# Epsilon as a third group of the variance's aggregation, in an eight-core transformer-layer kernel

## The edit

`bn_stats` writes six numbers for each tile. The buffer is widened to nine: a third group (count, mean, count times variance) that VectorE sets once at the start to count 0, mean 0 and 128 times epsilon. `bn_aggr` folds all three groups, so its variance comes out with epsilon added. The six additions of epsilon on VectorE, with their semaphores, are gone, and GpSimd's power reads the second column of `bn_aggr`'s result. Each `bn_stats` also waits for the third group to be written. For n = 0 the addition stays on GpSimd.

```diff
--- before.py
+++ after.py
@@ -90,9 +90,9 @@
         var0 = sb("var0", [P, TILES])
         dg = sb("dg", [P, TILES, P])
 
-        bst = sb("bst", [P, 4, TILES, 6])
+        bst = sb("bst", [P, 4, TILES, 9])
         mv = sb("mv", [P, 4, TILES, 2])
-        veps = sb("veps", [P, 4, TILES])
+        veps0 = sb("veps0", [P, TILES])
         rstd = sb("rstd", [P, 4, TILES])
         neg_half = sb("neg_half", [P, TILES])
         x1, x2, x4 = (sb(f"x{i}", [P, TILES, D]) for i in (1, 2, 4))
@@ -151,8 +151,8 @@
         r_mean, r_xc, r_var, r_qu, r_q, r_dg, x1_copied, x2_copied, x3_copied = (
             sem(f"r_{n}") for n in ("mean", "xc", "var", "qu", "q", "dg", "x1_copied", "x2_copied", "x3_copied"))
 
-        raw_st, stats, veps_ok, rstd_ok = ([sem(f"{n}{i}") for i in range(4)]
-                                           for n in ("raw_st", "stats", "veps_ok", "rstd_ok"))
+        raw_st, stats, rstd_ok = ([sem(f"{n}{i}") for i in range(4)] for n in ("raw_st", "stats", "rstd_ok"))
+        zero_bst, eps_ok, veps0_ok = (sem(n) for n in ("zero_bst", "eps_ok", "veps0_ok"))
         x_ok = [sem(f"x_ok{i}") for i in range(5)]
 
         w_sum, w_tot, w_mean, w_scale, w_round, w_clip, w_int, w_ok1, w_ok2 = (
@@ -303,11 +303,13 @@
                 one = slice(t, t + 1)
                 if n == 0:
                     gp.wait_ge(r_var, t + 1)
-                    nc.gpsimd.tensor_scalar(veps[:, 0, one], var0[:, one], EPS, None, ALU.add).then_inc(veps_ok[0], 1)
+                    nc.gpsimd.tensor_scalar(veps0[:, one], var0[:, one], EPS, None, ALU.add).then_inc(veps0_ok, 1)
+                    gp.wait_ge(veps0_ok, t + 1)
+                else:
+                    gp.wait_ge(stats[n], t + 1)
+                guarded = mv[:, n, t, 1:2] if n else veps0[:, one]
                 gp.wait_ge(half_ok, 1)
-                gp.wait_ge(veps_ok[n], t + 1)
-                nc.gpsimd.tensor_tensor(rstd[:, n, one], veps[:, n, one], neg_half[:, one], ALU.pow
-                                        ).then_inc(rstd_ok[n], 1)
+                nc.gpsimd.tensor_tensor(rstd[:, n, one], guarded, neg_half[:, one], ALU.pow).then_inc(rstd_ok[n], 1)
 
             def clip_w2():
 
@@ -641,6 +643,9 @@
         def _(dve):
             nc.vector.memset(warm[:], 0.0).then_inc(warm_ok, 1)
             nc.vector.memset(scratch[:], 0.0).then_inc(scratch_ok, 1)
+            nc.vector.memset(bst[:], 0.0).then_inc(zero_bst, 1)
+            dve.wait_ge(zero_bst, 1)
+            nc.vector.memset(bst[:, :, :, 8:9], D * EPS).then_inc(eps_ok, 1)
 
             def rotate_k0():
 
@@ -680,17 +685,13 @@
             def raw_statistics(n, t):
 
                 dve.wait_ge(x_ok[n], t + 1)
-                nc.vector.bn_stats(bst[:, n, t], source(n, t)).then_inc(raw_st[n], 1)
+                dve.wait_ge(eps_ok, 1)
+                nc.vector.bn_stats(bst[:, n, t, 0:6], source(n, t)).then_inc(raw_st[n], 1)
 
             def statistics(n, t):
 
                 dve.wait_ge(raw_st[n], t + 1)
                 nc.vector.bn_aggr(mv[:, n, t], bst[:, n, t]).then_inc(stats[n], 1)
-
-            def guard_variance(n, t):
-
-                dve.wait_ge(stats[n], t + 1)
-                nc.vector.tensor_scalar(veps[:, n, t:t + 1], mv[:, n, t, 1:2], EPS, None, ALU.add).then_inc(veps_ok[n], 1)
 
             def weight_mean(i):
 
@@ -861,7 +862,6 @@
             scale_w(0)
             centre_x(0)
             weight_mean(1)
-            guard_variance(1, 0)
             scale_w(1)
             apply_state(1, 1)
             measure_x(0)
@@ -871,7 +871,6 @@
             raw_statistics(1, 1)
             statistics(1, 1)
             centre_x(1)
-            guard_variance(1, 1)
             measure_x(1)
             step_x(1)
             quantise_x(1)
@@ -887,13 +886,11 @@
             add_ternary(0)
             raw_statistics(2, 0)
             statistics(2, 0)
-            guard_variance(2, 0)
             round_g1()
             normalise2(0)
             add_ternary(1)
             raw_statistics(2, 1)
             statistics(2, 1)
-            guard_variance(2, 1)
             keep_x2(0)
             keep_x2(1)
             normalise2(1)
@@ -906,14 +903,12 @@
             evacuate_pt(1, 1)
             raw_statistics(3, 0)
             statistics(3, 0)
-            guard_variance(3, 0)
             invert_weights(1)
             divide_values(1)
             normalise3(0)
             keep_x3(0)
             raw_statistics(3, 1)
             statistics(3, 1)
-            guard_variance(3, 1)
             normalise3(1)
             evacuate_xm1()
             keep_x3(1)
```

## The program it belongs to

```python
def _layernorm(x, axis=-1, eps=1e-05):
    m = jnp.mean(x, axis=axis, keepdims=True)
    v = jnp.var(x, axis=axis, keepdims=True)
    return (x - m) / jnp.sqrt(v + eps)

x = x + _L0_xattn_ref(_layernorm(x, axis=-1), ctx_1024, ctx_1024)
x = x + _L0_ffn_ref(_layernorm(x, axis=-1), L0_ffn_w1, L0_ffn_w2)
x = x + _L1_xattn_ref(_layernorm(x, axis=-1), ctx_1024, ctx_1024, ...)
x = x + _L1_ffn_ref(_layernorm(x, axis=-1), L1_ffn_W_exp, ...)
```

## Baseline

| what | value |
|---|---|
| time, median of 2 runs | 44.17 us (44.07 to 44.27) |
| profiled execution, its own time | 44.08 us |
| its span, slowest core (all: 41.6 to 42.4) | 42.4 us |
| TensorE (PE) busy | 37.7 us, 89%, 333 instructions |
| VectorE (DVE) busy | 29.3 us, 69%, 85 instructions |
| ScalarE (ACT) busy | 28.2 us, 67%, 69 instructions |
| GpSimd (POOL) busy | 28.8 us, 68%, 50 instructions |
| chain that ended last | PE 63%, DVE 18%, ACT 8%, issue 3% |
| VectorE's wait for the first load | 2.8 us |

### Profiler output for the unedited kernel

One profiled execution on the slowest core, in us unless ns is written; L12 is line 12 of the kernel. 1 busy time (PEld: TensorE's weight loads), 2 busy tenths in 40 slices (PEclk: granted clock), 3 DMA queues, 4 the chain that ended last, 5 costly groups with the idle time before them and its releaser, 6 DMA issues.

```text
span 42.4 us, 1014 instructions; the slowest of 8 cores (41.6 to 42.4 us)
## 1 busy us (share of the span) xinstructions
PE 37.7 (89%) x333; PEld 26.4 (62%) x333; DVE 29.3 (69%) x85; ACT 28.2 (67%) x69; POOL 28.8 (68%) x50
## 2 busy tenths in 40 slices
PE   0999999999999998978999999999999996799800
PEld 0332784379778582746997356557978975589600
DVE  0004995897789899999779699999779885340410
ACT  2910795595199978988999937969669384729000
POOL 4973997988981998899974999999998502300000
PEclk9999999999999999999999999999999999999999
DMA  0187969999889950000000000000000000000021
GB/s 0 12 306 130 100 212 309 271 296 347 238 291 274 345 221 8 0 0 0 23 0 0 0 8 8 0 0 0 15 0 0 0 0 0 0 0 0 0 75 49
DMA packets 1883, 3.74 MB, mean 88 GB/s; under 512 B 211, under 2 KB 982, under 8 KB 1878
## 3 DMA queue, kind: packets, MB, share of 16 engines
q1 hardware_dynamic: 1878, 3.69, 30.2%
HBM read 3.55 MB, written 0.13 MB: 87 GB/s over the span
## 4 chain that ended last, share of the span: by engine, by line
PE 63%; DVE 18%; ACT 8%; issue 3%; POOLq 1%; DVEq 0%
PE psum L928 10%; PE psum L950 9%; PE psum L935 9%; PE psum L1039 6%; PE psum L1054 5%; PE psum L1169 4%; PE psum L1067 3%; DVE amax L748 3%; ACT L486 3%; PE psum L943 3%; PE psum L1161 3%; DVE rden L820 2%; ACT ke L453 2%; PE psum L1025 2%; PE psum L1119 2%
## 5 line engine op out<-in xcount | busy, mean ns | idle before, releaser
L309 POOL TENSOR_TENSOR rstd<-veps,neg_half 128x1 f32<-128x1 f32 x8 | 4.5, 568 | 3.5 <-DVE veps L693 3.1
L928 PE MATMUL psum<-warm 128*128 128x512 bf16 (+1 forms) x13 | 5.0, 544 | 1.0 <-DVE warm L642 1.0
L950 PEld LDWEIGHTS psum<-pr,dg 128*128 128x128 f32 x32 | 4.0, 191 | 1.1 <-issue 0.7
L486 ACT ACT_TABLE_LOAD x3 | 3.8, 1283 | 0.8 <-PEq L1334 0.8
L950 PE MATMUL psum<-pr,dg 128*128 128x128 f32 x32 | 4.1, 278 | 0.0
L935 PE MATMUL psum<-kv,prefix 128*128 128x512 f32 x8 | 4.0, 624 | 0.0
L928 PEld LDWEIGHTS psum<-warm 128*128 128x128 bf16 x13 | 1.7, 141 | 2.8 <-issue 1.6
L583 ACT ACTIVATE gt<-psum,b_up 128x128 f32<-128x128 f32 x8 | 2.3, 370 | 1.6 <-PE psum L1161 1.6
L328 POOL TENSOR_TENSOR gup<-tree_pack_s,gup 128x32 f32<-128x32 f32 (+4 forms) x5 | 2.9, 570 | 0.4
L672 DVE TENSOR_TENSOR pr<-psum,q 128x512 f32<-128x512 f32 x4 | 2.8, 692 | 0.4 <-PE psum L935 0.2
L343 POOL TENSOR_TENSOR gdn<-tree_pack_s,gdn 128x32 f32<-128x32 f32 (+4 forms) x5 | 2.7, 547 | 0.3
(11 more groups left out here) (138 smaller groups left out, 99.9 us busy)
## 6 DMA issues: line engine op xcount, KB each, us to landing
tree_pack_s<-all_dram SPq DMA_DIRECT2D x1, 1016.0 KB, 9.0
w_pack_s<-all_dram SPq DMA_DIRECT2D x2, 256.0 KB, 6.2
diag_pack_s<-all_dram SPq DMA_DIRECT2D x1, 512.0 KB, 10.0
up_pack_s<-all_dram SPq DMA_DIRECT2D x1, 268.0 KB, 9.3
dn_pack_s<-all_dram SPq DMA_DIRECT2D x1, 260.0 KB, 6.8
k_pack_s<-all_dram SPq DMA_DIRECT2D x1, 256.0 KB, 3.0
ctx_pack_s<-all_dram SPq DMA_DIRECT2D x1, 196.0 KB, 6.8
attn_pack_s<-all_dram SPq DMA_DIRECT2D x1, 193.0 KB, 6.9
```

The lines of the kernel that those rows point to most:

```text
L309: nc.gpsimd.tensor_tensor(rstd[:, n, one], veps[:, n, one], neg_half[:, one], ALU.pow).then_inc(rstd_ok[n], 1)
L486: nc.scalar.activation(scratch[:, 1:2], scratch[:, 0:1], function)
L928: nc.tensor.matmul(bank[b][:, 0:columns], warm[:].broadcast_to([P, P]), warm[:].broadcast_to([P, columns]), start=True, stop=True)
L950: last = nc.tensor.matmul(retained[t][:, 0:D], dg[:, t], pr0[:, t, d], start=False, stop=(d == HD - 1))
```

## Measured

The edit saved 0.52% of the run time.

The changed kernel takes 44.0 us (median of 43 runs; 44.2 for 42 runs of the kernel before). The ratio is 0.9948, 95% interval 0.9929 to 0.9967: faster by 0.23 us, where 0.16 was forecast. The forecast range, 43.80 to 44.22 us, held it. The medians are over all runs, while every ratio in this document compares only the fast runs of the two kernels.

The account below looks back on a forecast made before the run. TensorE was busy 37.7 of 42.4 us and held 63% of the last-ending chain. Gains 0.04 + 0.19 less waits 0.05 and aggregation 0.02 gave 0.16 us off 44.17: 44.01 us, between 43.80 and 44.22.

Parts of the forecast that it names:

- The serial addition: Last normalisation, second token tile: reading the aggregation's result directly starts GpSimd's power 0.19 us earlier, all reaching the end.
- The waits: One more semaphore wait per statistic, and the power meeting a satisfied wait behind the last-coming one: 0.05 us cost on the chain.
- The aggregation of nine numbers for six: VectorE's aggregation, 0.18 us for 128x6, is mostly fixed cost; reading nine numbers costs 0.01 us at each of two places.
- the prediction's slower case: Aggregation grows by group from 0.18 to 0.27 us, added waits cost 0.07 us each time; kernel at 44.26 us.
- The first of the three `bn_stats` normalisations (n = 1): Addition shows 0.06 us on the chain, overlapping the subtraction before it; some 0.04 us come free before the reduction.
- The two additions of the next normalisation (n = 2): The chain there runs through ScalarE's table load and packed TensorE work, so removing these two additions gives nothing.
- The two new memsets: At the start on VectorE, they run while it waits 2.8 us for the first load, and cost nothing.

## Afterwards

### Why the prediction was nearly right, and which terms it mis-sized

**The main cause.** The gain lies in the passage from the last `bn_stats` to the last transpose, for the second token tile in the last normalisation. From the start of that `bn_stats` to the start of the last output addition the kernel took 5.14 to 5.15 us on all eight cores before and 4.90 to 4.91 us after: 0.24 us less, against 0.23 us by the ratio of the times (0.9948 of 44.2 us). GpSimd's power, which turns the variance into the reciprocal deviation, started 0.85 us after that `bn_stats` before and 0.61 us after, which is the same 0.24 us. Two things shortened the passage: an addition of epsilon that stood in it is gone (0.174 us, the longer aggregation already taken off), and GpSimd's wait for VectorE's result now travels with the power instead of standing ahead of it (0.064 us). With the change made for this one normalisation the kernel took 43.92 us (ratio 0.9945, 0.9907 to 0.9984) and this stretch was 4.91 us; with the change made for the two earlier ones alone it took 44.21 us (ratio 1.000, 0.9964 to 1.0036) and the stretch stayed 5.14 to 5.15 us.

**How the 0.24 us divides** (medians over the cores; the stretch is the one just named, from the last `bn_stats` to the last output addition; "order" is that of GpSimd's two waits ahead of its power):

| kernel | stretch, us | TensorE idle before the last transpose, us |
|---|---|---|
| before | 5.145 | 0.25 |
| before, order swapped | 5.081 | 0.19 |
| epsilon folded in, old order | 4.971 | 0.08 |
| the change (both) | 4.907 | 0.01 |

The addition, less the longer aggregation, is worth 0.174 us and the order 0.064 us, whichever of the two is taken first. The kernel with epsilon folded in for all three normalisations and that with it folded in for the last alone, both in the old order, have the same stretch.

**The serial addition, forecast at 0.19 us: right.** The prediction read that the addition stands between the aggregation and GpSimd's power and that all of it reaches the end. Alone it gave 0.174 us, which is about the 0.19 less the 0.014 us by which the aggregation grew.

**The waits, forecast as a cost of 0.05 us: wrong in sign, the main miss.** The prediction said that the power would now meet a satisfied wait behind the one that comes last, and that every `bn_stats` would pay for one more wait. The traces show something else: the wait named first goes with the power and the one named second is an instruction of its own that GpSimd's sequencer gets through beforehand. Before, the separate one was the one that came last: it took 0.02 us, followed by 0.07 us of issue, in front of the power. After, it is the wait for the constant -0.5, through at 32.8 us for a power that starts at 35.68. The hand-over, from the end of VectorE's result to the start of the power, fell from 0.14 to 0.08 us (medians over the cores). With the two waits of the kernel before swapped and nothing else, it fell to 0.08 us as well, and the stretch by 0.064 us. The row `35.68 0.02 POOLq L308` in the chain of the kernel before already named the wait that stood alone, and its line was the second of the two. The prediction had that row and counted its 0.02 and 0.07 us as there before, but did not take them off after the change; it charged 0.05 us for waits, an amount that no row showed. The extra wait of `bn_stats` cost nothing that shows: from the start of the operation ahead of the last one to its own start it is 0.23 us before (34.71 to 34.94) and 0.22 us after (34.85 to 35.07), though the added wait has a row of its own, 21 ns in front of each of the six.

**The aggregation of nine numbers for six, forecast as a cost of 0.01 us at each of two places: right.** Its median went from 182 to 196 ns, 0.014 us for the third group, far from the 0.09 us by which the prediction's slower case had it grow:

```profile
L688 DVE BATCH_NORM_AGGREGATE mv<-bst x6: 181/182/183, 11.2 to 35.3; 128x2 f32<-128x6 f32 x6
```

```profile
L694 DVE BATCH_NORM_AGGREGATE mv<-bst x6: 194/196/197, 11.4 to 35.4; 128x2 f32<-128x9 f32 x6
```

**The first of the three `bn_stats` normalisations (n = 1), forecast as a gain of 0.04 us: nothing came.** The chain of the kernel before gave 0.06 us to the addition between the subtraction of the mean and the reduction to the largest value, and the prediction took most of it for a gain. After the change the same passage, on the same core:

```profile
14.15 0.30 DVE L689 BATCH_NORM_STATS2 bst<-psum 128x6 f32<-128x128 f32 x1
14.48 0.20 DVE L694 BATCH_NORM_AGGREGATE mv<-bst 128x2 f32<-128x9 f32 x1
14.71 0.36 DVE L716 TENSOR_SCALAR psum<-psum,mv 128x128 f32<-128x128 f32 x1
15.11 0.29 DVE L722 TENSOR_REDUCE amax<-psum 128x1 f32<-128x128 f32 x1
```

The reduction starts 15.11 - 14.71 = 0.40 us after the subtraction. In the kernel before:

```profile
14.21 0.30 DVE L683 BATCH_NORM_STATS2 bst<-psum 128x6 f32<-128x128 f32 x1
14.54 0.18 DVE L688 BATCH_NORM_AGGREGATE mv<-bst 128x2 f32<-128x6 f32 x1
14.76 0.36 DVE L715 TENSOR_SCALAR psum<-psum,mv 128x128 f32<-128x128 f32 x1
15.03 0.15 DVE L693 TENSOR_SCALAR veps<-mv 128x1 f32<-128x1 f32 x1
15.15 0.29 DVE L721 TENSOR_REDUCE amax<-psum 128x1 f32<-128x128 f32 x1
```

There it was 15.15 - 14.76 = 0.39 us, and on every core of both kernels it lies between 0.39 and 0.40 us: the reduction starts just after the subtraction's result either way (15.12 and 15.15 before, 15.07 and 15.11 after), and the addition ran in the shadow of that. The chain gave the span to the addition because it was what ran in it. From `bn_stats` to the reduction the passage even grew, from 0.94 to 0.96 us in the median of the cores, by the longer aggregation.

**The two additions of the next normalisation (n = 2), forecast at nothing: nothing shows.** With the change made for n = 1 and n = 2 alone the ratio was 1.000 (0.9964 to 1.0036), an interval that would hide 0.15 us either way. The stretch of the last normalisation did not move.

**The two new memsets, forecast at nothing: right.** They ended at 1.20 us, and VectorE's first work on loaded data started at 3.32 us.

**What was luck.** Two misses pulled in opposite directions. The 0.05 us charged for the waits was a gain of 0.064 us, a miss of 0.11 us, and the 0.04 us counted in the earlier normalisation never came. So the forecast gain of 0.16 us lies nearer to the measured 0.23 us than it would with the term of the waits alone off.

**The bound.** The 0.25 us that TensorE sat idle before the last transpose has shrunk to 0.01 us, and the chain now runs over TensorE's work for the first tile instead. That 0.25 us was the most that could come back here, and that a further shortening of this passage would bring next to nothing, is argued from those rows and was not tried.

**What stays open.** With the waits swapped in every normalisation the measured ratio was 0.9945 (0.9901 to 0.9989), more than the 0.064 us of the stretch would give (0.9985, inside the interval). With the swap for the last normalisation alone it was 0.9996 (0.9966 to 1.0026). Whether the swap does something in the earlier ones was not separated from the spread; in its trace the last `bn_stats` started no earlier (median over the cores 34.51 us, 34.44 before). How wide the spread is, two kernels with the same stretch of 4.97 us show: folded in everywhere with the old order 0.9982, folded in for the last normalisation alone with the old order 0.9947.

### What to carry to other kernels

Do not multiply the saving of one instruction by their count. Of six equal additions one stood with its full duration in series with the end, and it was the gain. Look for the idle time of the busiest engine behind it (here 0.25 us): by the argument above it bounds what can come back. Where a GpSimd instruction waits for two semaphores, see in the trace which of them stands as an instruction of its own, and let that be the one that comes early: here that was worth 0.064 us of the stretch, for a swap of two lines. An instruction that the chain shows for a few hundredths between two dependent ones may be only filling the wait between them; compare the starts of the dependent pair, not the length of the piece.

### What the runs showed of the hardware that was not expected

On GpSimd, with the last-coming wait as an instruction of its own, the power started 0.14 to 0.15 us after the end of VectorE's result; with the same wait carried by the power itself it started 0.07 to 0.08 us after, on all eight cores, in four kernels each.

`bn_aggr` took a third group with count 0 for 14 ns (182 to 196 ns).

VectorE's 128x128 addition for the second query tile took 0.29 us on 62 of the 64 cores of the eight profiled runs. On the other two it took 1.16 and 1.12 us, and there GpSimd's 1.04 us product on 128x512 had started 0.03 and 0.07 us ahead of it. On one core the product started 0.06 us after the addition, and the addition took its 0.29 us. That the product held the addition back is argued from these rows and was not tested.
